# A two-layer gated network on one core: GpSimd's share of a mixer, the order around two seams, and the loads of x

## The chip, the cores and the metric

The kernel runs on one core of a Trainium2 chip. A core has five engines with their own instruction streams: TensorE (PE in the profile, its weight loads PEld), VectorE (DVE), ScalarE (ACT), GpSimd (POOL) and SyncE (SP), which here only issues DMAs. They wait for each other through semaphores that the kernel sets and waits for by hand. The metric is the device time of one execution in microseconds (us); lower is better.

## The reference

The input `x` has 8 batches of 128 channels by 256 positions, and so has the context `ctx`. Two layers follow each other; each has a mixer and a feed-forward, and each adds its result to `x` through a gate:

```python
x = x + jnp.tanh(g_xattn[0]) * _L0_xattn_ref(_layernorm(x, axis=-1), L0_xattn_k, fside_S2_0, ctx_2048, ctx_2048, 8)
x = x + jnp.tanh(g_ffn[0]) * _L0_ffn_ref(_layernorm(x, axis=-1), ...)
x = x + jnp.tanh(g_xattn[1]) * _L1_xattn_ref(ctx_2048, ctx_2048, _layernorm(x, axis=-1), L1_xattn_ssm_kernel, L1_xattn_D, 8)
x = x + jnp.tanh(g_ffn[1]) * _L1_ffn_ref(_layernorm(x, axis=-1), ...)
```

A mixer takes, for each of 16 heads of 8 channels, all 64 products of a channel of one input with a channel of another, convolves each along the 256 positions with the head's kernel, multiplies by the query and sums over one of the two channel indices:

```python
kv = jnp.einsum('bhil,bhjl->bijhl', k_, v_)
y = jnp.fft.irfft(kv_f * kernel_f, n=fft_size)[..., :L]
out = y + kv * D[None, None, None, :, None]
out = jnp.einsum('bijhl,bhil->bjhl', out, q_)
```

In the second layer both factors of the product are `ctx`, and only the query is the normalised `x`. The first feed-forward sends each token to one of 8 experts and adds a shared one; the second has 64 experts of width 64, of which each token uses the 8 with the largest logits, weighted by a softmax, and a shared expert with a sigmoid gate. All of it is in float32.

## The kernel before

**Layout.** Channels or positions lie on the 128 partitions. The work on `x` goes by quarters `q` of two batches: statistics on VectorE (`norm_stats`: `bn_stats` and `bn_aggr` into `mv`), the deviation on GpSimd (`rstd_of`: `ve`, `negmean`, `rstd`, `shift`), normalising on ScalarE into `XN` (`normed_quarter`), turning on TensorE through PSUM, and a copy out of PSUM into `VT` on ScalarE (`turned_one`). Statistics number n = 0 to 3 belong to the four normalisations.

**Start.** SyncE issues x in two halves and ctx in two halves. ScalarE reverses the first half of ctx along the positions into `CR`, VectorE the second (L1050); TensorE turns ctx, the reversed ctx and the normalised x, and the products of the first mixer are made by GpSimd (L557).

**First mixer.** In a loop over heads GpSimd makes products into `KV`, TensorE convolves them as three matmuls with Toeplitz tiles `TW` (L1508 to L1510), VectorE multiplies by the query and sums.

**First feed-forward.** Tokens are written sorted by expert (eight indirect DMAs `xsort` of GpSimd), read back as 15 blocks of 128 tokens, go through their expert (L1600 to L1642 on TensorE, `silu_block` and others on ScalarE), are written to `ysort`, and gathered into `XS` by eight more indirect DMAs of GpSimd (`gather(b)`, L610).

**Second mixer.** Its 32 pieces `g` are 16 heads for each half of the batches. Since ctx is symmetric in its two factors, only 48 of the 64 products are made. GpSimd makes them with two operations (`product1(g)`, L591 and the corner L596). The slots for them are five in `XN`, five in `OT` and ten in `KV`, so that 20 pieces are made while the first feed-forward's blocks run, and the other 12 in the same slots of `KV` once those are convolved. TensorE convolves a piece in six passes (`convolve1(g)`, L1701 to L1703), ScalarE copies it out of PSUM with three copies and completes the 64 (`conv_out(g)`, L835 to L837), VectorE multiplies by the query and sums (`times_query1(g)` L1227, `sums1(g)` L1235). For g below 16 these stand in a row on VectorE, between the gathered tokens' statistics (n = 2) and the statistics n = 3. The pieces of the second half are done one by one inside the steps of the second feed-forward.

**Second feed-forward.** 32 pairs of experts are gone through twice, for the two halves of the tokens, so `g` runs from 0 to 63. Each float32 matrix is taken as a high part, rounded, and a low rest, and each product as three matmuls (`split_product`, L1741 to L1743). A pair has four such products up (12 matmuls) and two down (6 matmuls). The chain of a pair: SyncE loads the raw weights `WR`, ScalarE makes the high part `WH` (`high`, L847), GpSimd the low part `WL` (`low`, L635), TensorE `up`, ScalarE `silu` (L898), VectorE `product` (L1293) and `weighted` (L1299, by each token's weight of that expert from `WB`), ScalarE the high part `HI` (L905), VectorE the low part `LO` (`hidden_low`, L1303), TensorE `down`. All buffers are double. TensorE's `step(g)` is `up(g + 2)` and `down(g)`; ScalarE's is

```python
def step(g, u, k):
    silu(g, u)
    high(0, g + 2, u, 16 * (k + 2))
    high(1, g, u, 16 * (k + 1))
    hidden_high(g, u)
```

The logits and weights of the second half's tokens are made in between steps 18 and 30: TensorE turns the normalised quarters, routes, turns the logits; VectorE finds the maxima (`best`, `kept`), ScalarE makes exponentials (`exps`, L867), VectorE the softmax; the turned weights go to memory (`wtok`, issued by ScalarE, L889), from where `WB` is read.

The order on every engine is the order of the code, written out by hand; nothing else decides it.

## Time and profile before

| | us |
|---|---|
| median of 3 runs | 487.27 (486.68 to 489.42) |
| the profiled execution | 487.75 |
| its span on the core | 485.9 |

| engine | busy us | share of the span |
|---|---|---|
| PE (matmul) | 464.7 | 96% |
| PEld (weight load) | 342.0 | 70% |
| DVE | 330.2 | 68% |
| ACT | 227.7 | 47% |
| POOL | 266.5 | 55% |

The shares are means over the whole span. A stretch in which TensorE is not the busiest engine has its own bound, and there the instruction that ends a wait is what counts: the profile gives, for an instruction with idle time before it, that time and who ended it, in square brackets. A timeline's row may join several instructions of a kind (x2, x4); its duration is then their sum. Matmul rows overlap by their pipeline.

### The profile page before, as it was taken

The numbers are of one execution on the slowest core, as the hardware profiler recorded it, in microseconds if no ns is written. First come the engines' busy times: TensorE is split into PE (matmuls) and PEld (weight loads), VectorE is DVE, ScalarE is ACT, GpSimd is POOL, SyncE is SP. The second block draws the span as 40 slices with busy tenths as digits, with TensorE's granted clock in tenths as the row PEclk, the third lists the DMA queues.
The fourth block names the chain that finished last, engine by engine and source line by source line (L and its number), as shares of the span: only waits on it lengthen the run. The fifth ranks groups of instructions, "written<-read, shape, count | busy, mean of one in ns | idle before, by whom it ended". The sixth has DMA issues, their size and how long they took to land.

```text
span 485.9 us, 7768 instructions
## 1 busy us (share of the span) xinstructions
PE 464.7 (96%) x1993; PEld 342.0 (70%) x1994; DVE 330.2 (68%) x500; ACT 227.7 (47%) x497; POOL 266.5 (55%) x300
## 2 busy tenths in 40 slices
PE   6999999989998996899999999999999999999995
PEld 3644454545566995668888888777888888888883
DVE  3689983322223698569999986766777677777763
ACT  3510006413332887555555555564554555555551
POOL 4587422794003895726565658545666555555550
PEclk8999999989999999899999999999999999999999
DMA  7099660222222630135556553435655655555441
GB/s 237 8 305 358 243 195 2 78 63 77 86 65 76 176 98 0 43 121 155 164 158 163 156 164 110 153 100 149 181 176 154 194 162 162 162 162 161 159 123 43
DMA packets 51602, 67.33 MB, mean 139 GB/s; under 512 B 6682, under 2 KB 32186, under 8 KB 51580
## 3 DMA queue, kind: packets, MB, share of 16 engines
q1 hardware_dynamic: 42608, 54.94, 37.9%
q10 hardware_dynamic: 8204, 10.03, 6.0%
q0 software_dynamic: 768, 2.10, 1.4%
q8 instruction: 10, 0.16, 0.1%
q14 instruction: 12, 0.10, 0.1%
HBM read 60.72 MB, written 6.32 MB: 138 GB/s over the span
## 4 chain that ended last, share of the span: by engine, by line
PE 79%; DVE 8%; issue 5%; POOL 3%; DMA 2%; ACT 1%; DVEq 0%; POOLq 0%; ACTq 0%
PE PS L1741 16%; PE PS L1743 16%; PE PS L1742 16%; PE PS L1624 6%; PE PS L1510 3%; PE PS L1509 3%; PE PS L1508 3%; PE PS L1642 3%; DVE Y L1227 2%; PE PS L1405 2%; DVE OT L1235 2%; PE PS L1470 2%; POOL xsort L582 1%; PE PS L1415 1%; POOL WL L635 1%
## 5 line engine op out<-in xcount | busy, mean ns | idle before, releaser
L635 POOL TENSOR_TENSOR WL<-WR,WH 128x256 fp32r<-128x256 f32 (+1 forms) x128 | 153.5, 1219 | 117.5 <-ACT WH L847 117.5
L1741 PE MATMUL PS<-XH,WH 128*128 128x512 f32 x256 | 101.1, 395 | 1.7 <-POOL WL L635 1.5
L1743 PE MATMUL PS<-XH,WL 128*128 128x512 f32 x256 | 99.7, 390 | 0.0
L1742 PE MATMUL PS<-XL,WH 128*128 128x512 f32 x256 | 99.6, 389 | 0.0
L1299 DVE TENSOR_TENSOR TK<-SI,WB 128x512 f32<-128x512 f32 x62 | 81.5, 1315 | 6.5
L905 ACT ACTIVATE HI<-TK 128x512 fp32r<-128x512 f32 x64 | 40.5, 633 | 88.6 <-DVE TK L1299 87.6
L847 ACT ACTIVATE WH<-WR 128x256 fp32r<-128x256 f32 (+1 forms) x128 | 65.0, 522 | 14.6 <-PE PS L1743 14.6
L1303 DVE TENSOR_TENSOR LO<-TK,HI 128x512 fp32r<-128x512 f32 x64 | 45.1, 704 | 32.2 <-ACT HI L905 32.2
L1293 DVE TENSOR_TENSOR SI<-SI,PS 128x512 f32<-128x512 f32 x64 | 43.6, 681 | 20.3 <-ACT SI L898 20.2
L1741 PEld LDWEIGHTS PS<-XH,WH 128*128 128x128 f32 x256 | 48.1, 188 | 13.0 <-POOL WL L635 2.6
L1743 PEld LDWEIGHTS PS<-XH,WL 128*128 128x128 f32 x256 | 48.1, 188 | 10.2
L1742 PEld LDWEIGHTS PS<-XL,WH 128*128 128x128 f32 x256 | 48.1, 188 | 10.0 <-issue 0.2
L1741 PE MATMUL PS<-HI,WH 128*128 128x512 f32 x128 | 50.0, 390 | 1.0 <-DVE LO L1303 1.0
L1743 PE MATMUL PS<-HI,WL 128*128 128x512 f32 x128 | 49.9, 390 | 0.0
L1742 PE MATMUL PS<-LO,WH 128*128 128x512 f32 x128 | 49.8, 389 | 0.0
L898 ACT ACTIVATE SI<-PS 128x512 f32<-128x512 f32 x64 | 38.1, 596 | 21.1 <-PE PS L1743 20.6
L686 ACT ACTIVATE XN<-X,shift,rstd 128x256 f32<-128x256 f32 x32 | 17.3, 594 | 50.1 <-POOL shift L551 50.0
L557 POOL TENSOR_TENSOR KV<-VT,CRT 128x1024 f32 (+1 forms) x16 | 30.9, 1947 | 10.3 <-PE PS L1510 5.6
L1227 DVE TENSOR_TENSOR Y<-Y,VT 128x512 f32<-128x512 f32 x32 | 32.4, 1014 | 0.0
L1624 PE MATMUL PS<-GU,XBT 128*128 x60 | 30.6, 638 | 0.8 <-ACT XBT L790 0.8
L1189 DVE TENSOR_TENSOR HB<-SG,PS 128x256 f32<-128x256 f32 x15 | 6.3, 422 | 36.7 <-ACT SG L798 36.7
L610 POOL DMA_INDIRECT XS<-ysort,sloti x8 | 7.9, 991 | 39.5 <-DMA ysort<-YB 37.6
(208 smaller groups left out, 716.6 us busy)
## 6 DMA issues: line engine op xcount, KB each, us to landing
WR<-w SPq DMA_DIRECT2D x64, 256.0 KB, 2.7
WB<-wtok SPq DMA_DIRECT2D x124, 128.0 KB, 2.8
WR<-w SPq DMA_DIRECT2D x64, 128.0 KB, 2.4
GU<-gu ACTq DMA_DIRECT2D x8, 512.0 KB, 9.7
CRT<-kp1d SPq DMA_DIRECT2D x10, 256.0 KB, 3.8
TW<-kp SPq DMA_DIRECT2D x16, 128.0 KB, 5.8
DN<-dn ACTq DMA_DIRECT2D x8, 256.0 KB, 9.6
xsort<-zero ACTq DMA_DIRECT2D x1, 1920.0 KB, 10.8
```

The lines of the kernel that those rows point to most:

```text
L635: pool.tensor_tensor(WL[:, u, w], WR[:, u, w], WH[:, u, w].bitcast(F32), ALU.subtract).then_inc(s_wl[part], 1)
L847: act.activation(WH[:, u, w], WR[:, u, w], ACT.Copy).then_inc(s_wh[part], 1)
L898: act.activation(SI[:, u, :], bank(2 * u), ACT.Silu).then_inc(s_si, 1)
L905: act.activation(HI[:, u, :], TK[:, u, :], ACT.Copy).then_inc(s_hi, 1)
L1227: dve.tensor_tensor(pairs(Y1[:, g % H, :]), pairs(Y1[:, g % H, :]), over_j(half_head(VT, g // H, g % H), ROWS), ALU.mult).then_inc(s_z[1], 1)
L1293: dve.tensor_tensor(SI[:, u, :], SI[:, u, :], bank(2 * u + 1), ALU.mult).then_inc(s_mul, 1)
L1299: dve.tensor_tensor(TK[:, u, :], SI[:, u, :], WB[:, u, :], ALU.mult).then_inc(s_tw, 1)
L1303: dve.tensor_tensor(LO[:, u, :], TK[:, u, :], HI[:, u, :].bitcast(F32), ALU.subtract).then_inc(s_lo, 1)
L1624: last = pe.matmul(bank(4 + par), XBT[:, par, k, :], GU0[:, bass.ds(e, 1), k, :].rearrange("p o f -> p (o f)"), start=k == 0, stop=k == LT ...
L1741: pe.matmul(dst, high, xh, start=start, stop=False)
L1742: pe.matmul(dst, high, xl, start=False, stop=False)
L1743: return pe.matmul(dst, low, xh, start=False, stop=stop)
```

## The change

- **Slots.** The spare slots are 14 (in `XN`, `VT` and `OT`) instead of ten, with the ten in `KV` 24: 24 pieces are made ahead and 8 later. GpSimd waits for `shared_gu` before the first, since `VT` is still read until then.
- **Head 0.** Piece 0 is convolved into PSUM bank 6 before the first feed-forward's blocks and copied out by ScalarE between the blocks' first turns and their first silu.
- **Deviations.** VectorE makes `negmean`, so GpSimd's `rstd_of` has three operations instead of four. Of the gathers, four stand before the first deviation of n = 2, one before the second, three behind it. The third quarter's statistics are made behind head 4, and its deviation behind GpSimd's products of pieces 24 and 25.
- **Shared heads.** The products by the query of heads 3, 7 and 11 are GpSimd's.
- **Start.** x is issued in four quarters, each with its own semaphore; VectorE reverses the second half of ctx between its first and its second copy of `VT`.
- **Seam behind the stage.** Four pieces instead of three are convolved behind the turning back; ScalarE normalises the first quarter of n = 3 between the pieces 30 and 31.
- **Second logits.** TensorE turns and routes one step later, VectorE's `best` and `kept` come one step later, and ScalarE does the silu and high parts of pair 25 ahead of `exps(1)`. SyncE issues the store of the weights, and waits for it.
- **Tail.** Both last `up` come before the last four `down`; ScalarE does both last silus first, VectorE both last products and weightings before the two low parts.

A few semaphores are joined (`ffn0`, `late`). Without context lines, with the parts that only move a function or rename a semaphore left out:

```diff
@@ -43,2 +43,3 @@
-SPARE = 5
-MADE = 2 * SPARE + KVS
+SPARE = 14
+MADE = SPARE + KVS
+SHARED_HEADS = (3, 7, 11)
@@ -136,5 +137,9 @@
-            if g < 2 * SPARE:
-                t = XN if g < SPARE else OT
-                t = t[:, :, :].rearrange("p a c -> p (a c)")
-                return t[:, ROWS * SYM * (g % SPARE):ROWS * SYM * (g % SPARE + 1)]
-            return KVH[:, g % KVS, :]
+            if g < SPARE:
+                t, k = ((XN, 0), (XN, 384), (VT, 0), (VT, 384), (XN, 768), (VT, 768), (OT, 0), (OT, 384), (XN, 1152),
+                        (VT, 1152), (VT, 1536), (XN, 1536), (OT, 1024), (OT, 1408))[g]
+                return t[:, :, :].rearrange("p a c -> p (a c)")[:, k:k + ROWS * SYM]
+            return KVH[:, (g - SPARE) % KVS, :]
+        def conv_bank(g):
+            return CBANK[g % 4] if g else 6
...
+        s_zp = sem("times_query1_by_gpsimd")
@@ -384,4 +390,5 @@
-            for name, dst, src in (("x", X, x_n), ("ctx", CN, c_n)):
-                for half in range(2):
-                    b = slice(4 * half, 4 * half + 4)
-                    sp.dma_start(dst[:, b, :], src[:, b, :]).then_inc(s_in[name + str(half)], 16)
+            for q in range(4):
+                sp.dma_start(X[:, two(q), :], x_n[:, two(q), :]).then_inc(s_in[f"x{q}"], 16)
+            for half in range(2):
+                b = slice(4 * half, 4 * half + 4)
+                sp.dma_start(CN[:, b, :], c_n[:, b, :]).then_inc(s_in[f"ctx{half}"], 16)
@@ -481,0 +489,6 @@
+            def store_weights(n):
+                sp.wait_ge(s_wts, n + 1)
+                sp.dma_start(wtok[:, 512 * n:512 * n + 512], WTS[:, 512 * n:512 * n + 512]
+                             ).then_inc(s_in[f"wtok{n}"], 16)
+                sp.wait_ge(s_in[f"wtok{n}"], 16)
@@ -500 +513 @@
-            sp.wait_ge(s_in["wtok0"], 16)
+            store_weights(0)
@@ -511 +524 @@
-            sp.wait_ge(s_in["wtok1"], 16)
+            store_weights(1)
@@ -542 +555 @@
-                    pool.wait_ge(s_var[n], 2 * q + 2)
+                    pool.wait_ge(s_var[n], 3 * q + 2)
@@ -547,2 +560 @@
-                    pool.tensor_scalar(negmean[:, b], mv[:, b, 0], -1.0, None, ALU.mult).then_inc(s_ve[n], 1)
-                    pool.wait_ge(s_ve[n], 2 * q + 2)
+                    pool.wait_ge(s_ve[n], q + 1)
@@ -550,0 +563 @@
+                    pool.wait_ge(s_var[n], 3 * q + 3)
@@ -601,0 +615 @@
+            pool.wait_ge(s_shgu, 2)
@@ -614 +628,8 @@
-            for b in range(5):
+            def times_query1(g):
+                pool.wait_ge(s_y1, 3 * g + 3)
+                pool.wait_ge(s_tv[2], 2)
+                pool.tensor_tensor(pairs(Y1[:, g, :]), pairs(Y1[:, g, :]), over_j(half_head(VT, 0, g), ROWS),
+                                   ALU.mult).then_inc(s_zp, 1)
+            for b in range(4):
@@ -617 +638 @@
-            gather(5)
+            gather(4)
@@ -619 +640 @@
-            for b in range(6, B):
+            for b in range(5, B):
@@ -621 +641,0 @@
-            rstd_of(2, (2,))
@@ -624 +644,9 @@
-            for g in range(MADE, 2 * H):
+            times_query1(SHARED_HEADS[0])
+            for g in range(MADE, MADE + 2):
+                product1(g)
+            times_query1(SHARED_HEADS[1])
+            rstd_of(2, (2,))
+            for g in range(MADE + 2, MADE + 4):
+                product1(g)
+            times_query1(SHARED_HEADS[2])
+            for g in range(MADE + 4, 2 * H):
@@ -752,3 +780,3 @@
...
@@ -806,0 +835,13 @@
+            def conv_out(g):
+                act.wait_ge(s_conv[1], g + 1)
+                if g >= H:
+                    act.wait_ge(s_red[1], g + 1 - H)
+                y, full = bank(conv_bank(g), ROWS * SYM), Y1[:, g % H, :]
+                act.activation(rows_of(full, PAIRS)[:, :, 0:HALF * HEAD], lower(y), ACT.Copy).then_inc(s_y1, 1)
+                act.activation(pairs(full)[:, :, HALF:HEAD, HALF:HEAD], corner(y), ACT.Copy).then_inc(s_y1, 1)
+                act.activation(pairs(full)[:, :, HALF:HEAD, 0:HALF],
+                               lower(y).rearrange("p a (i j) -> p a j i", i=HALF)[:, :, HALF:HEAD, :], ACT.Copy
+                               ).then_inc(s_y1, 1)
@@ -808,0 +850 @@
+            conv_out(0)
...
-                act.wait_ge(s_wts, n + 1)
-                act.dma_start(wtok[:, 512 * n:512 * n + 512], WTS[:, 512 * n:512 * n + 512]
-                              ).then_inc(s_in[f"wtok{n}"], 16)
@@ -917 +943 @@
-            for g in range(5):
+            for g in range(1, 5):
@@ -925 +951 @@
-            for g in range(7, 14):
+            for g in range(7, 18):
@@ -928 +954 @@
-            for g in range(14, 16):
+            for g in range(18, 20):
@@ -931 +957 @@
-            for g in range(16, H + 8):
+            for g in range(20, H + 8):
@@ -933 +959 @@
-            act.wait_ge(s_in["ws1"], 16)
+            act.wait_ge(s_in["late"], 32)
@@ -946,3 +972,4 @@
-            for g in range(2 * H - 2, 2 * H):
-                conv_out(g)
-            normed_half(3, 0)
+            conv_out(2 * H - 2)
+            normed_quarter(3, forward, 0)
+            conv_out(2 * H - 1)
+            normed_quarter(3, forward, 1)
@@ -972 +999,4 @@
-            steps(24, 26)
+            steps(24, 25)
+            silu(25, 1)
+            high(0, 27, 1, 16 * 14)
+            high(1, 25, 1, 16 * 13)
@@ -973,0 +1004 @@
+            hidden_high(25, 1)
@@ -996,0 +1028 @@
+            for g in range(2 * NP1 - 2, 2 * NP1):
@@ -1025,0 +1058,3 @@
+                    dve.wait_ge(s_var[n], 3 * q + 2)
+                    dve.tensor_scalar(negmean[:, two(q)], mv[:, two(q), 0], -1.0, None, ALU.mult
+                                      ).then_inc(s_var[n], 1)
@@ -1034 +1069 @@
-            norm_stats(0, lambda q: dve.wait_ge(s_in["x" + str(q // 2)], 16))
+            norm_stats(0, lambda q: dve.wait_ge(s_in[f"x{q}"], 16))
@@ -1038 +1073,5 @@
-            v_out_of_psum((0, 1))
+            v_out_of_psum((0,))
+            dve.wait_ge(s_in["ctx1"], 16)
+            dve.tensor_copy(CR[:, 4:8, :, :], CN[:, 4:8, :].rearrange("c b (t m) -> c b t m", t=LT)[:, :, :, ::-1]
+                            ).then_inc(s_rev[1], 1)
+            v_out_of_psum((1,))
@@ -1049,3 +1087,0 @@
-            dve.wait_ge(s_in["ctx1"], 16)
-            dve.tensor_copy(CR[:, 4:8, :, :], CN[:, 4:8, :].rearrange("c b (t m) -> c b t m", t=LT)[:, :, :, ::-1]
-                            ).then_inc(s_rev[1], 1)
@@ -1222 +1258 @@
-            norm_stats(2, gathered, (0, 1, 2))
+            norm_stats(2, gathered, (0, 1))
@@ -1225,0 +1262,2 @@
+                if g in SHARED_HEADS:
+                    return
@@ -1231 +1269,4 @@
-                dve.wait_ge(s_z[1], g + 1)
+                if g in SHARED_HEADS:
+                    dve.wait_ge(s_zp, SHARED_HEADS.index(g) + 1)
+                else:
+                    dve.wait_ge(s_z[1], g + 1 - sum(h < g for h in SHARED_HEADS))
@@ -1234 +1275 @@
-                    dve.wait_ge(s_conv[1], 2 * SPARE)
+                    dve.wait_ge(s_conv[1], 8)
@@ -1243,0 +1285,2 @@
+                if g == 4:
+                    norm_stats(2, gathered, (2,))
@@ -1366 +1409 @@
-            steps(23, 24)
+            steps(23, 25)
@@ -1368 +1411 @@
-            steps(24, 25)
+            steps(25, 26)
@@ -1370 +1413 @@
-            steps(25, 27)
+            steps(26, 27)
@@ -1394 +1437 @@
-            with dve.Fori(19, NP1) as i:
+            with dve.Fori(19, NP1 - 1) as i:
@@ -1396,0 +1440,5 @@
+            for g in range(2 * NP1 - 2, 2 * NP1):
+                product(g, g % 2)
+                weighted(g, g % 2, NP1 - 1)
+            for g in range(2 * NP1 - 2, 2 * NP1):
+                hidden_low(g, g % 2)
...
@@ -1647,0 +1695,15 @@
+            def convolve1(g):
+                y = conv_bank(g)
+                pe.wait_ge(s_T[1][g % TWS // 2], 16 * (g // TWS + 1) + (16 * H // GROUP if g % TWS < 8 else 0))
+                pe.wait_ge(s_kv[1], 2 * g + 2)
+                if g >= 4:
+                    pe.wait_ge(s_y1, 3 * (g - 3))
+                t, kv = toeplitz_slot(g), product_slot(g)
+                near, far = t[:, 0, 0:P], t[:, 0, P:2 * P]
+                n = 4 * SYM
+                early, late = kv[:, 0:n], kv[:, n:2 * n]
+                pe.matmul(PS[:, y, 0:n], near, early, start=True, stop=True)
+                pe.matmul(PS[:, y, n:2 * n], near, late, start=True, stop=False)
+                pe.matmul(PS[:, y, n:2 * n], far, early, start=False, stop=True).then_inc(s_conv[1], 1)
@@ -1651,0 +1714 @@
+            convolve1(0)
@@ -1675,0 +1739 @@
+            pe.wait_ge(s_y1, 3)
...
@@ -1811 +1860 @@
-            for g in range(7):
+            for g in range(1, 7):
@@ -1817 +1866 @@
-            for g in range(9, 16):
+            for g in range(9, 20):
@@ -1821 +1870 @@
-            for g in range(16, 2 * H - 3):
+            for g in range(20, 2 * H - 4):
@@ -1824 +1873 @@
-            for g in range(2 * H - 3, 2 * H):
+            for g in range(2 * H - 4, 2 * H):
...
@@ -1856 +1905 @@
-            steps(18, 21)
+            steps(18, 22)
@@ -1858,2 +1906,0 @@
-            steps(21, 22)
-            route_half(2)
@@ -1860,0 +1908,2 @@
+            route_half(2)
+            steps(23, 24)
@@ -1862 +1911 @@
-            steps(23, 26)
+            steps(24, 26)
@@ -1873 +1922 @@
-            with pe.Fori(19, NP1 - 1) as i:
+            with pe.Fori(19, NP1 - 2) as i:
@@ -1876,0 +1926,2 @@
+                up(g, g % 2, 1)
+            for g in range(2 * NP1 - 4, 2 * NP1):
```

What this does to the order, at three places. First GpSimd's stream at the second mixer's beginning, from the gathers on (`XS<-ysort,sloti`), before:

```order
L610 DMA XS<-ysort,sloti 128x256 x5
L546 TENSOR_SCALAR ve<-mv 128x2
L547 TENSOR_SCALAR negmean<-mv 128x2
L549 TENSOR_TENSOR rstd<-ve,neghalf 128x2
L551 TENSOR_TENSOR shift<-negmean,rstd 128x2
L610 DMA XS<-ysort,sloti 128x256
L546 TENSOR_SCALAR ve<-mv 128x2
L547 TENSOR_SCALAR negmean<-mv 128x2
L549 TENSOR_TENSOR rstd<-ve,neghalf 128x2
L551 TENSOR_TENSOR shift<-negmean,rstd 128x2
L610 DMA XS<-ysort,sloti 128x256 x2
L546 TENSOR_SCALAR ve<-mv 128x2
```

and after (`Y<-Y,VT` is a head's product by the query):

```order
L624 DMA XS<-ysort,sloti 128x256 x4
L559 TENSOR_SCALAR ve<-mv 128x2
L561 TENSOR_TENSOR rstd<-ve,neghalf 128x2
L564 TENSOR_TENSOR shift<-negmean,rstd 128x2
L624 DMA XS<-ysort,sloti 128x256
L559 TENSOR_SCALAR ve<-mv 128x2
L561 TENSOR_TENSOR rstd<-ve,neghalf 128x2
L564 TENSOR_TENSOR shift<-negmean,rstd 128x2
L624 DMA XS<-ysort,sloti 128x256 x3
L632 TENSOR_TENSOR Y<-Y,VT 128x512
L604 TENSOR_TENSOR KV<-CN 128x8x32
L609 TENSOR_TENSOR KV<-CN 128x8x16
```

One gather of 128 x 256 has moved from ahead of each deviation to behind it, every deviation lacks its `negmean`, and the third deviation no longer stands right behind the gathers: a product by the query and the pieces 24 and 25 come first.

Second, ScalarE around the exponentials of the second logits, before, from pair 25's hidden part on:

```order
L905 ACTIVATE HI<-TK 128x512
L867 ACT_TABLE_LOAD
L867 ACTIVATE ex<-ex 128x256
L868 ACTIVATE exs<-LG 128x4
L898 ACT_TABLE_LOAD
L898 ACTIVATE SI<-PS 128x512
L847 ACTIVATE WH<-WR 128x512
```

and after, from pair 25's silu on:

```order
L924 ACTIVATE SI<-PS 128x512
L876 ACTIVATE WH<-WR 128x512
L876 ACTIVATE WH<-WR 128x256
L896 ACT_TABLE_LOAD
L896 ACTIVATE ex<-ex 128x256
L897 ACTIVATE exs<-LG 128x4
L931 ACTIVATE HI<-TK 128x512
L924 ACT_TABLE_LOAD
L924 ACTIVATE SI<-PS 128x512
```

Pair 25's silu and both high parts (128x512 for pair 27's up, 128x256 for pair 25's down) stand ahead of the first table load, and pair 25's hidden part behind the exponentials. The second table load stands ahead of pair 26's silu in both.

Third, ScalarE's tail, the last two pairs, before:

```order
L898 ACTIVATE SI<-PS 128x512
L847 ACTIVATE WH<-WR 128x256
L905 ACTIVATE HI<-TK 128x512
L898 ACTIVATE SI<-PS 128x512
L847 ACTIVATE WH<-WR 128x256
L905 ACTIVATE HI<-TK 128x512
L985 ACTIVATE OT<-PS 128x512
```

and after:

```order
L924 ACTIVATE SI<-PS 128x512 x2
L876 ACTIVATE WH<-WR 128x256
L931 ACTIVATE HI<-TK 128x512
L876 ACTIVATE WH<-WR 128x256
L931 ACTIVATE HI<-TK 128x512
L1016 ACTIVATE OT<-PS 128x512
```

Both silus come first, then high part and hidden part for each pair.

## Rows read from the trace of the kernel before

**Rows 1.** The page: chain that ended last, by engine.

```profile
PE 79%; DVE 8%; issue 5%; POOL 3%; DMA 2%; ACT 1%; DVEq 0%; POOLq 0%; ACTq 0%
```

**Rows 2.** Windows: length, busy us of PE, PEld, DVE, ACT, POOL, clock, DMA.

```profile
166.00:187.30 21.30, 19.41 (x121) 18.93 (x120) 21.18 (x32) 18.48 (x76) 18.66 (x28) 1.00 0.32 92
320.00:340.00 20.00, 18.34 (x80) 14.01 (x79) 12.49 (x18) 11.89 (x22) 8.75 (x8) 1.00 0.41 120
475.00:480.00 5.00, 4.03 (x18) 2.93 (x17) 2.07 (x3) 1.65 (x3) 0.80 (x1) 1.00 0.00 0
10.00:13.00 3.00, 3.00 (x14) 2.41 (x14) 1.69 (x7) 2.79 (x5) 2.43 (x8) 0.50 0.71 245
```

**Rows 3.** Start: timeline (start, us, engine, instruction, idle before); ctx's issues.

```profile
5.68 0.75 DVE L1022 BATCH_NORM_STATS2 stt<-X 128x6 f32<-128x256 f32 x2 [5.68 <-DMA X<-x]
...
11.33 0.83 PEld L1405 LDWEIGHTS PS<-K,CN 128*128 128x128 f32 x4 [0.53 <-DMA CN<-ctx]
...
13.34 0.69 DVE L1031 COPY VT<-PS 128x512 f32<-128x512 f32 x1 [1.62 <-PE PS L1405]
...
15.08 0.69 DVE L1050 COPY KV<-CN 128x1024 f32<-128x1024 f32 x1
...
15.82 0.42 PEld L1405 LDWEIGHTS PS<-K,KV 128*128 128x128 f32 x4 [0.58 <-DVE KV L1050]
...
18.18 7.67 POOL L557 TENSOR_TENSOR KV<-VT,CRT 128x1024 f32<-128x1024 f32 x4 [4.68 <-DVE VT L1031]
...
L387 SPq DMA_DIRECT2D CN<-ctx x2: 499/722/946, 1.8 to 2.3; - x2
...
DMA to landing us min/median/max: 9.5/9.9/10.3
```

**Rows 4.** Timeline around the first feed-forward's first block.

```profile
96.60 0.63 POOL L591 TENSOR_TENSOR XN<-CN 128x256 f32<-128x256 f32 x1
97.17 0.41 POOL L596 TENSOR_TENSOR XN<-CN 128x128 f32<-128x128 f32 x1
...
100.17 0.89 PE L1600 MATMUL PS<-K,XB 128*128 128x128 f32 x4 [1.09 <-DMA XB<-xsort]
...
104.89 0.38 ACT L798 ACTIVATE SG<-PS 128x256 f32<-128x256 f32 x1 [3.40 <-PE PS L1624]
```

**Rows 5.** Timeline of the second mixer's beginning, GpSimd, ScalarE, VectorE.

```profile
158.90 0.23 POOL L546 TENSOR_SCALAR ve<-mv 128x2 f32<-128x2 f32 x1
...
160.67 1.09 POOL L610 DMA_INDIRECT XS<-ysort,sloti  x1 [0.15 <-issue]
...
163.49 1.09 ACT L686 ACTIVATE XN<-X,shift,rstd 128x256 f32<-128x256 f32 x2
...
165.96 1.29 DVE L1227 TENSOR_TENSOR Y<-Y,VT 128x512 f32<-128x512 f32 x2
```

**Rows 6.** Timeline, VectorE's product and GpSimd's corner product of one head each.

```profile
170.16 0.86 DVE L1227 TENSOR_TENSOR Y<-Y,VT 128x512 f32<-128x512 f32 x1
...
170.44 0.84 POOL L596 TENSOR_TENSOR KV<-CN 128x128 f32<-128x128 f32 x1
```

**Rows 7.** Timeline, ScalarE after the second mixer's first half.

```profile
193.47 1.09 ACT L686 ACTIVATE XN<-X,shift,rstd 128x256 f32<-128x256 f32 x2 [0.49 <-POOL shift L551]
```

**Rows 8.** Timeline around the second logits' exponentials, ScalarE, GpSimd, TensorE.

```profile
319.79 1.28 ACT L867 ACT_TABLE_LOAD   x1
...
324.11 2.41 POOL L635 TENSOR_TENSOR WL<-WR,WH 128x512 fp32r<-128x512 f32 x2 [5.92 <-ACT WH L847]
...
325.42 0.50 PE L1741 MATMUL PS<-XH,WH 128*128 128x512 f32 x1 [1.07 <-POOL WL L635]
...
339.60 0.50 PE L1741 MATMUL PS<-XH,WH 128*128 128x512 f32 x1 [0.26 <-POOL WL L635]
```

**Rows 9.** Timeline of the tail, ScalarE and TensorE.

```profile
475.02 0.60 ACT L898 ACTIVATE SI<-PS 128x512 f32<-128x512 f32 x1 [1.30 <-PE PS L1743]
...
478.67 0.47 PE L1741 MATMUL PS<-HI,WH 128*128 128x512 f32 x1 [0.97 <-DVE LO L1303]
```

46 lines of the change are left out of this document (11 added, 35 removed).

## The prediction

> **What bounds the kernel now.** I read the chain that ended last first: TensorE holds 79% of it, VectorE 8%, GpSimd 3% [rows 1]. So a part that leaves TensorE's work alone can only gain where TensorE waits. The windows say where: in 166.00 to 187.30 us VectorE is busy 21.18 of 21.30 us, the only long stretch that is not TensorE's (the second mixer's first half, 16 heads); in 320 to 340 us TensorE misses 1.66 of 20 us; in 475 to 480 us it misses 0.97 us [rows 2]. The fourth place is the start, where nothing can run before x and ctx have landed [rows 3]. The change touches these four. I number heads and expert pairs as the code does (`g`).
>
> **Start.** The first statistics begin at 5.68 us, when half of x has landed; quarters start them earlier, and the negative mean moves from GpSimd to VectorE. But this gain ends at a wait: TensorE's fourth step waits for ctx until 11.33 us, ScalarE's reversal of ctx comes right after it. ctx is issued at 1.78 and about 2.33 us and takes 9.5 and 10.3 us, so it lands at 11.28 and 12.6 us [rows 3]. The same bytes precede it after the change, so I leave both landings where they are. What does gain is the second reversal (L1050, 0.69 us): VectorE does it at 15.08 us between two products, and TensorE waits 0.58 us for it. Moved to 12.6 us it stands in an idle stretch of VectorE (it waits 1.62 us for TensorE there), and everything behind it is earlier by 0.61 us, its step; GpSimd's first product, at 18.18 us, follows VectorE's last copy. TensorE's own chain gains the 0.34 to 0.4 us that it waited. Bounds: if the two further x issues (about 0.47 us each) push ctx's landing by their length, it is +0.95 - 0.4, a loss of about 0.5; if TensorE's clock no longer falls (it was granted 0.50 from 10 to 13 us, level 1.2 of 2.4 GHz, after waiting for the first normalised x), perhaps 1.0. I take **-0.45**. The first mixer's loop behind it is TensorE's without a gap, and passes this on.
>
> **First feed-forward, head 0 ahead of the blocks.** TensorE waits 1.09 us for the sorted tokens until 100.17 us; a head's convolution is six passes, 0.975 us. Its product is ready at 97.58 us: GpSimd has finished its eight scatters at 96.60 [rows 4], and the wait added there (`shared_gu`, TensorE's work of 95.4 us) is over by then; queued behind it are only GpSimd's other products, wanted at 155 us. ScalarE's three copies (0.75 us) fall in the 3.4 us before its first silu. So it costs nothing, at most 0.1 if cover is short and 0.98 without cover. Making 24 instead of 20 products ends at 119 us; GpSimd is then idle until 152.8. The negative means in the second normalisation cost VectorE about 0.2 us per quarter and save GpSimd 0.3; TensorE is busy with its filler matmuls in that stretch: 0, from -0.1 to +0.3.
>
> **Seam.** GpSimd's gather of 160.67 us (1.09 us long) and the fifth one stood ahead of the two deviations. Now one of them stands between, and the first deviation starts when its variance is there, 158.6 instead of 158.90 us, and is 0.3 us shorter. The second: deviation one ends at 159.9, a gather 161.1, then 0.3 + 0.8 + 0.2 gives 162.6 us for ScalarE's normalising instead of 163.49 [rows 5]. ScalarE and TensorE are one head further (head 0 is done), so the turned quarter is out at 165.1 and VectorE starts the heads at 165.15 instead of 165.96: 0.8 earlier. The third quarter's statistics, which before ended at that same 165.96, are then put behind head 4.
>
> VectorE's stage, worked through in order. A pair of product and sum takes 0.60 + 0.60 = 1.20 us alone and 1.38 us when GpSimd computes. The lines of 170 us show why: VectorE's product takes 0.86 instead of 0.68, and GpSimd's corner product 0.84, that took 0.41 at 97.17 us with VectorE idle [rows 4, 6]: the two wait for each other. The Trainium skill ("SBUF — State Buffer", section "SBUF: two separate sides") has a rule that speaks against this change: whichever of a GpSimd operation and a VectorE operation with two SBUF inputs starts first has the port pair for its whole length, and the other one fully blocks. By that rule the trace agrees in kind; taken at its full length behind a sum, each of the three moved products would hold VectorE up in the way of rival (d), 1.4 instead of 0.4 us in all, and the gain would be 2.0 instead of 3.0 us. Before: 21.2 us for 32 operations. After: 13 products and 16 sums are 29 x 0.60 = 17.4; the moved statistics 1.9 + 0.2 = 2.1; eight products of GpSimd are left there, two of them beside the statistics, six at 0.18 = 1.1; GpSimd's own three: I size them from 1.92 us for 1024 columns [rows 3] and 0.63 for 256 [rows 4] as 0.63 + 256 x 1.68 ns = 1.06 us; one of them meets VectorE's product and holds it about 0.4. Sum 21.0, ending at 186.1 against 187.15: **-1.05** with the 0.8 in it. VectorE waits for none of the three: they end at about 168.4, 173.6 and 178.8, and are wanted at 169.3, 175.9 and 180.5.
>
> Not all of this arrives. Behind the stage stand four heads' convolutions instead of three (3.9 instead of 2.9 us), and ScalarE puts one head's copies between the two normalisings. The second of these starts at 192.65 by my count, instead of 193.47 [rows 7]: ScalarE busy with head 31, not the deviation, is late. I take **-0.8**; ends -1.3 (all that the earlier start and shorter deviations offer) and +0.3 (ScalarE's backlog: normalising quarter 2 waits for GpSimd until 175.2, with ten heads' copies, 0.78 us each, behind it, and TensorE waits for that quarter ahead of head 20).
>
> **Second logits.** At 319.79 us ScalarE loads the exponential's table (1.28 us), and comes back with another load; pair 26's silu and the high parts of weights stand behind both. GpSimd therefore idles 5.92 us until 324.11, and TensorE 1.07 us until 325.42; then 0.26 at 339.60 for the same reason, with two small gaps between [rows 8]. Now the silu and both high parts of pair 25 and 27 go ahead of the load. Worked through: VectorE's maxima end at 316.7; ScalarE has pair 25's three copies out at 315.5, the load 316.8, exponentials 317.3, the hidden part 318.8, the load back 320.1, silu 320.6, high part 321.1, low part 322.4. TensorE wants that at 324.0: 1.6 us of slack where it was 1.07 late. In exchange TensorE turns the quarter a step (4.1 us) later, so ScalarE waits 1.0 us at 303.3 and 0.5 to 1.0 at 309; its silus there have 3 us of slack. Around 332.7 I still get a gap of 0.3 us (the shared silu ahead of a high part). ScalarE gives its store of the weights to SyncE, which takes away 0.47 + 0.1 us at 336.6, and so the 0.26. SyncE then waits about 2.6 us for the landing, from about 338.7; behind it are the loads of pair 34, wanted 5 us later. Of 1.66 + 0.2 for restarts 0.4 stays: about -1.45 by the sum; I take **-1.3**, from -0.2 (the gap only moves) to -1.7.
>
> **Tail.** After the last up matmul comes a chain of silu, product, weighting, high and low part, 475.02 to 478.53 us, covered by two downs (2.7 us): TensorE waits 0.97 [rows 9]. Now both ups come first, at 473.46, and three downs (4.1 us) are left beside the chain. But buffers come free late: ScalarE's high part of pair 62 waits for down 60 (474.99), hidden part until 475.95, low part 476.67, so down 62 starts at 476.8 instead of 476.2, and down 63 ends at 479.8 instead of 480.3: **-0.45**, from -0.1 to -1.1 (all of the gap).
>
> **Sum.** 0.45 + 0.8 + 1.3 + 0.45 = 3.0 us. The profiled execution took 487.75 us with a span of 485.9, so 484.75 and 482.9 for one like it. It lies 0.48 above the median of the runs, 487.27; against that, **484.3 us**.
>
> **Rivals.**
> (a) The gap at 320 us only moves: the later turn holds ScalarE up at 303 and 309, and the return load stands ahead of pair 26. For it: GpSimd waits for ScalarE in every step. Against: at least 1.6 us of slack in my count. Gain 1.7: 485.6.
> (b) The seam's gain is lost in ScalarE's queue (normalising at 175.2, four heads behind the stage). For it: ScalarE was busy 18.5 of the 21.3 us. Gain 2.2: 485.1.
> (c) More than forecast: the clock stays up at the start and the products meet no VectorE product. Gain 4.0: 483.3.
> (d) Slower: the two engines wait for each other, three times. A product of GpSimd of length D that starts with VectorE's sum holds VectorE's next product back by D - 0.60. The cost is 3 x (D - 0.60) instead of the 0.4 above, so the gain is 3.4 - 3 x (D - 0.60): 2.0 at 1.06 us, nothing from D = 1.73 on. For it: GpSimd's corner product took 2.1 times its time when VectorE met it [rows 4, 6]; at 2.2 us the change loses 1.4 us, 488.7. Against it: GpSimd's products of 1024 columns took 1.92 us, and these have 512 [rows 3].
>
> **Chances.** Forecast 0.50, (a) 0.16, (b) 0.12, (c) 0.13, (d) 0.09. 0.5% is 2.4 us, about what a measurement tells from no change. The forecast lies 0.6 us beyond it: four fifths of it are faster (0.40), all of (c), a third of (b), an eighth of (a): 0.59. Slower by that much are two thirds of (d): 0.06. The rest 0.35. Range: a gain of 4.5 to 0.5, 482.8 to 486.8 us.
>
> **What would show it.** Right: the first statistics before 5 us, ctx waited for until 11.3; GpSimd's first product at 17.6; VectorE's heads a stage of about 21 us that ends 1.5 us earlier than now (0.45 of it from the start); GpSimd's three products 1.0 to 1.3 us; no wait for WL of 0.9 us or more near 320 us; TensorE's last gaps summing to about 0.6. Wrong: ctx landing after 12 us; VectorE waiting for GpSimd before a sum; ScalarE idle ahead of quarter 2 for more than 2 us with TensorE idle beside it; a new TensorE wait at pair 26 to 30.

## The result, and the profile after

The changed kernel takes **482.52 us** (median of 10 runs, 481.56 to 484.16) against 487.08 us of the kernel before in the same comparison. The ratio is 0.9906, 95% interval 0.9886 to 0.9926: faster by 4.6 us, where 3.0 was forecast. The sign was right, and so was the class held likeliest (faster by more than 0.5%). The range, which ended at 482.8 us, was not: the time lies 0.3 us below it. The profiled execution took 482.74 us with a span of 480.9, which is 5.0 us less than the one before.

The chain that ended last, by engine, in the page of the changed kernel, answers to [rows 1]. Its shares add to 67%, so only their order can be read: TensorE, then VectorE.

```profile
PE 53%; DVE 6%; issue 3%; POOL 2%; ACT 2%; DMA 1%; DVEq 0%; POOLq 0%; ACTq 0%
```

The stretches of [rows 2] in the changed kernel, as windows (length, busy us and instructions of PE, PEld, DVE, ACT, POOL, granted clock, DMA share, GB/s), and two more, behind TensorE's waits at 100 and at 193 us:

```profile
10.00:13.00 3.00, 1.70 (x9) 1.66 (x9) 2.51 (x11) 2.20 (x5) 2.21 (x6) 0.64 0.84 270
101.00:104.00 3.00, 2.62 (x8) 1.26 (x8) 0.01 (x1) 1.48 (x6) 3.00 (x7) 1.00 0.26 87
164.00:185.30 21.30, 18.46 (x114) 17.89 (x112) 21.20 (x36) 16.91 (x71) 18.46 (x23) 1.00 0.32 88
194.00:197.00 3.00, 2.47 (x14) 1.36 (x13) 0.53 (x3) 1.37 (x4) 2.81 (x3) 1.00 0.37 87
300.00:340.00 40.00, 39.95 (x184) 32.34 (x183) 31.19 (x51) 23.89 (x48) 24.36 (x20) 1.00 0.47 139
470.00:475.00 5.00, 4.28 (x19) 3.10 (x17) 2.52 (x4) 1.88 (x4) 1.53 (x2) 1.00 0.00 0
```

The two added ones in the kernel before:

```profile
101.00:104.00 3.00, 2.64 (x5) 1.18 (x5) 0.00 (x0) 0.39 (x2) 3.00 (x7) 0.63 0.30 87
194.00:197.00 3.00, 2.39 (x8) 1.50 (x9) 1.69 (x2) 1.64 (x4) 2.64 (x3) 0.50 0.08 8
```

Three things stand in these lines. VectorE's stage is as full as before (21.20 of 21.30 us busy). The second logits have lost all of their gaps (0.05 us idle in 40, where the kernel before had 1.66). And twice in the kernel before, but not after, TensorE ran at the lower of its two levels, 1.2 of 2.4 GHz: its busy time is the same in 101 to 104 us, for 5 matmuls instead of 8.

The four places of the prediction in the changed kernel's timelines. The start (beside [rows 3]):

```profile
11.34 1.11 PE L1453 MATMUL PS<-K,CN 128*128 128x128 f32 x4 [1.30 <-DMA CN<-ctx]
...
16.05 0.69 DVE L1066 COPY VT<-PS 128x512 f32<-128x512 f32 x1 [0.85 <-PE PS L1453]
...
18.55 5.76 POOL L570 TENSOR_TENSOR KV<-VT,CRT 128x1024 f32<-128x1024 f32 x3 [5.63 <-DVE VT L1066]
```

ctx lands at 11.3 us as forecast, but GpSimd's first product starts at 18.55 us, not at 17.6. The second normalisation, for which nothing was forecast, has a wait that the kernel before had not:

```profile
78.20 0.66 PE L1453 MATMUL PS<-K,XN 128*128 128x128 f32 x4 [0.32 <-ACT XN L714]
```

VectorE's stage, with GpSimd's three heads (L632), the VectorE product that met one of them, and TensorE's wait for the third quarter:

```profile
165.94 1.65 POOL L632 TENSOR_TENSOR Y<-Y,VT 128x512 f32<-128x512 f32 x1 [0.46 <-DVE OT L1276]
...
171.87 1.26 POOL L632 TENSOR_TENSOR Y<-Y,VT 128x512 f32<-128x512 f32 x1
...
177.64 1.72 POOL L632 TENSOR_TENSOR Y<-Y,VT 128x512 f32<-128x512 f32 x1
...
172.17 1.52 DVE L1265 TENSOR_TENSOR Y<-Y,VT 128x512 f32<-128x512 f32 x1
...
176.11 0.63 PE L1453 MATMUL PS<-K,XN 128*128 128x128 f32 x4 [2.09 <-ACT XN L714]
```

And the tail (beside [rows 9]): the last but one low part takes 0.87 us beside a product of GpSimd, and TensorE waits 0.72 us for it instead of 0.97.

```profile
470.74 0.80 POOL L663 TENSOR_TENSOR WL<-WR,WH 128x256 fp32r<-128x256 f32 x1 [5.09 <-ACT WH L876]
...
471.22 0.87 DVE L1346 TENSOR_TENSOR LO<-TK,HI 128x512 fp32r<-128x512 f32 x1 [0.28 <-ACT HI L931]
...
472.23 0.47 PE L1790 MATMUL PS<-HI,WH 128*128 128x512 f32 x1 [0.72 <-DVE LO L1346]
```

### The profile page after: what moved, and what is told of

It is laid out like the page before. It is cut to its first block, busy times and chain, and to the rows that moved or that the text cites. A ratio compares the mean times of both kernels' runs of the same rounds, so it can differ in the third digit from the quotient of the medians.

```text
span 480.9 us, 7779 instructions
## 1 busy us (share of the span) xinstructions
PE 459.8 (96%) x1993; PEld 340.7 (71%) x1994; DVE 332.1 (69%) x513; ACT 226.8 (47%) x497; POOL 264.9 (55%) x287
## 4 chain that ended last, share of the span: by engine, by line
PE 53%; DVE 6%; issue 3%; POOL 2%; ACT 2%; DMA 1%; DVEq 0%; POOLq 0%; ACTq 0%
PE PS L1790 17%; PE PS L1792 16%; PE PS L1791 16%; DVE OT L1276 2%; DVE Y L1265 2%; POOL WL L663 2%; DMA XS<-ysort,sloti 1%; PE PS L1518 1%; PE PS L1588 1%; ACT XN L714 1%; PE PS L1453 1%; POOL XS L624 0%; POOL XL L669 0%; PE PS L1893 0%; DVE keep L1315 0%
## 5 line engine op out<-in xcount | busy, mean ns | idle before, releaser
L1346 DVE TENSOR_TENSOR LO<-TK,HI 128x512 fp32r<-128x512 f32 x64 | 46.4, 725 | 31.6 <-ACT HI L931 31.5
L1265 DVE TENSOR_TENSOR Y<-Y,VT 128x512 f32<-128x512 f32 x29 | 30.1, 1041 | 3.8 <-ACT VT L736 3.8
L1671 PE MATMUL PS<-GU,XBT 128*128 x60 | 28.7, 603 | 0.7 <-ACT XBT L818 0.7
L1790 PEld LDWEIGHTS PS<-HI,WH 128*128 128x128 f32 x128 | 24.0, 188 | 6.1 <-POOL WL L663 1.1
```

The lines of the kernel that those rows point to most:

```text
L1265: dve.tensor_tensor(pairs(Y1[:, g % H, :]), pairs(Y1[:, g % H, :]), over_j(half_head(VT, g // H, g % H), ROWS), ALU.mult).then_inc(s_z[1], 1)
L1346: dve.tensor_tensor(LO[:, u, :], TK[:, u, :], HI[:, u, :].bitcast(F32), ALU.subtract).then_inc(s_lo, 1)
L1790: pe.matmul(dst, high, xh, start=start, stop=False)
```

## How two profiles were compared

One pair of profiles misleads here, as the experiments showed. So the kernel was cut at instructions that all kernels have (first Toeplitz matmul, first turned block, first convolution behind the blocks, VectorE's first product of the second mixer, first turning back, low parts 0, 19, 39 and 61 of the hidden layer), and each stage was taken from every profile in which it is as in one of the two kernels: four built on the kernel before, twelve on the changed one. Runs also carry their own mean granted clock. Of the kernel before, 30 of 91 timed runs had 0.993 or more and a median of 485.77 us; the other 61 had 487.44. Of the changed one 6 of 10 had it, with 481.84 us; the other four 483.43. So the median of the runs at 0.993 or more is given beside the ratios, as "at the same clock"; with few runs it is rough (about 0.5 us). Where 17 or 18 matmuls of ones stand at the start, these runs have clocks of 0.994 to 0.999, and the comparison is no longer quite at one clock.

## The experiments

**b_fill100.** Is it the clock behind the wait at 100 us?

```diff
             pe.wait_ge(s_shh, 4)
+            keep_warm(6, 4)
```

> The kernel before with four matmuls of ones (0.21 us each, result unused) in TensorE's wait for the sorted tokens near 100 us; nothing else is changed, no head is moved. Theory C (the wait of 1.09 us lets TensorE's clock fall, and head 0 ahead of the blocks gained by keeping it up): the granted clock stays 1.00 from 101 to 104 us, where it was 0.63; the first eight expert matmuls take 3.7 us as in the changed kernel instead of 5.4; the blocks end about 1.2 us earlier and so does the kernel: 0.997 to 0.998 of before. Rival M (the changed kernel gained there because head 0's 0.98 us of convolution stood in the wait instead of at the second mixer's beginning): the matmuls of ones move no work, so the clock may do what it likes and the time stays within 0.2 us of before.

Measured: 0.9997 (0.9975 to 1.0019). Its profile has clock 1.00 from 101 to 104 us and eight expert matmuls in 3.69 us, as theory C said, and the first convolution at 153.67 instead of 155.36 us. Of the 2.35 us that the blocks became shorter, 0.7 is not the clock's but the loop's, as the experiments below show. The span of the profile is 1.1 us shorter than before's: 0.6 us were lost at the start and 0.7 ahead of VectorE's heads, and a fall at 186 us (eight turns in 1.97 us) has taken the place of the one at 194 us. The timed runs gain nothing, 0.3 us at the same clock, though their interval (1.2 us faster to 0.9 slower) has room for part of it. So the clock does cost what was said where it falls; that filling this one wait makes the kernel faster is not shown.

**b_fill191.** The same at the other place.

```diff
+            keep_warm(1, 6)
             turn_normed_half(3, 0, 6)
```

> The kernel before with six matmuls of ones (1.3 us) ahead of the turning of the first quarter behind the second mixer's first half, where TensorE waited 1.78 and then 0.92 us near 192 us. Theory C (in the changed kernel the fourth convolution behind the stage left 0.81 us of that wait, and so the clock did not fall): granted clock 1.00 from 194 to 197 us where it was 0.50, the first router matmuls 1.0 instead of 1.9 us, logits and everything behind them 1.2 to 1.4 us earlier, 0.997 of before. Rival (the 1.3 us that the changed kernel gained between the second normalised quarter and the logits come from ScalarE's order, quarter 0 between the heads 30 and 31): no change.

Measured: 0.9998 (0.9981 to 1.0016). The clock holds at 194 us and fell at 102 us. From the second turned quarter to the first low part it takes 16.9 us; the kernel before, with the fall, 17.9. Again no gain in the timed runs. Both theories missed: one fall costs about 1 us there, but one filler does not decide how many a run has.

**a_head0_back** and **a_h0back_shift3.** Head 0 behind the blocks again; and the same with as many matmuls ahead of the block loop as head 0 has, at the start.

```diff
-            convolve1(0)
...
-            for g in range(1, 7):
+            for g in range(7):
                 convolve1(g)
```

```diff
-            keep_warm(0, WARM_START)
+            keep_warm(0, WARM_START + 3)
```

> The changed kernel with head 0 convolved and copied out behind the first feed-forward's blocks again, all else as changed. Theory C: TensorE waits 1.0 to 1.5 us near 99.4 us, its clock falls to 0.5 behind that, the first eight expert matmuls take 5.4 us, the blocks end 1.2 us later than in the changed kernel, and up to 0.98 us more is lost at the second mixer's beginning, where one head more stands ahead of the two turns: 1.2 to 2.2 us slower than the changed kernel, 0.993 to 0.995 of before. Rival M (only work was moved): blocks at the same time, at most 0.98 us slower, 0.991 to 0.9925 of before.

> The changed kernel with head 0 put back behind the blocks, and three matmuls of ones more at the start (17 instead of 14): as many matmuls as head 0's are, ahead of the block loop as in the changed kernel, but no work moved and the wait of 1.1 us near 99.5 us left open. Four pairs of blocks in the loop take 6.30 us each in the kernel before, in it with the filler at 191 us and in the changed one with head 0 put back, and 6.13 us in all nine others. Theory P (what decides is how many instructions of TensorE stand ahead of the loop): 6.13 us, 0.7 us over the stage, so that 0.7 of the 1.8 us that putting head 0 back cost at the same clock was not head 0's. Rival (head 0, or a filled wait, decides): 6.30 us.

Measured: 0.9952 (0.9934 to 0.9970) and 0.9921 (0.9896 to 0.9946). In neither profile did the clock fall at 101 us, with TensorE waiting 1.12 and 1.08 us. This is the timeline and the window of a_h0back_shift3:

```profile
99.60 0.83 PE L1646 MATMUL PS<-K,XB 128*128 128x128 f32 x4 [1.08 <-DMA XB<-xsort]
...
101.00:104.00 3.00, 3.00 (x8) 1.33 (x8) 0.42 (x1) 0.38 (x1) 3.00 (x7) 1.00 0.31 87
```

The first run's time lies where theory C put it (1.8 us slower than the changed kernel at the same clock; 0.7 us in the profiles), but not for its reason. What differs is the loop over the blocks: its pairs take 6.30 us with head 0 put back, and 6.13 with the three matmuls added at the start, while the wait is open in both. TensorE at the loop's return, in the kernel before:

```profile
119.06 1.03 PE L1642 MATMUL PS<-DN,HBT 128*128 x4
120.06 1.98 PE L1624 MATMUL PS<-GU,XBT 128*128 x4
```

and in the changed one:

```profile
117.82 1.03 PE L1689 MATMUL PS<-DN,HBT 128*128 x4
118.69 1.94 PE L1671 MATMUL PS<-GU,XBT 128*128 x4
```

From one group to the next it is 1.00 us and 0.87, and the next group takes 1.98 and 1.94: 0.17 us per turn of the loop, less than a row shows as idle. Over the loop's four turns it makes 0.7 us. The runs at 0.993 or more of a_h0back_shift3 have a median of 481.73 us, those of a_start18 below, with the start's clock held too but head 0 ahead, 481.79: no gain of head 0's shows there either.

**b_shift4.** The number of matmuls ahead of the loop alone, on the kernel before.

```diff
-            keep_warm(0, WARM_START)
+            keep_warm(0, WARM_START + 4)
```

> The kernel before with four more matmuls of ones at the very start, where TensorE waits for the first normalised x anyway; it only puts every later instruction of TensorE four matmuls further on, as the four of the filler at 100 us did for those behind them. In the profiles the pairs of expert blocks take 6.31 us where nothing stands ahead of them (the kernel before, and the changed one with head 0 put back) and 6.14 us where head 0 or the filler does: 0.7 us over the stage. Theory P (where the loop's instructions lie decides): with the shift the pairs take 6.14 us, the stage from the first turned block to the last gate is 0.7 us shorter, the kernel 0.7 us faster at the same clock. Theory W (a stage that TensorE enters with a wait of 1.1 us behind it runs in another rhythm): 6.31 us as before, no change.

Measured: 0.9969 (0.9940 to 0.9997), a kernel 1.5 us faster (0.1 to 2.9) by four matmuls of ones. The loop's pairs take 6.13 us: theory P. The clock held at the start too, and the first Toeplitz matmul came at 19.82 instead of 20.63 us. Windows of this profile, the start and a fall behind TensorE's wait for VectorE's stage, where the kernel before had none:

```profile
10.00:15.00 5.00, 4.45 (x33) 3.53 (x34) 4.48 (x12) 3.71 (x7) 3.55 (x10) 1.00 0.44 150
185.00:189.00 4.00, 3.94 (x18) 3.94 (x18) 2.62 (x8) 0.29 (x2) 0.58 (x3) 0.59 0.02 4
```

**a_late3.** Three convolutions behind the turning back instead of four.

```diff
-            for g in range(20, 2 * H - 4):
+            for g in range(20, 2 * H - 3):
...
-            for g in range(2 * H - 4, 2 * H):
+            for g in range(2 * H - 3, 2 * H):
```

> The changed kernel with three heads' convolutions instead of four behind the turning back, the fourth ahead of it. Theory C: TensorE's wait for the first normalised quarter grows from 0.81 to 1.8 us, the clock falls to 0.5 from about 192.5 us, the router matmuls take 1.9 instead of 1.0 us, and the kernel is 1.2 to 1.4 us slower than the changed one, 0.993 to 0.994 of before. Rival (the fourth convolution only fills a wait, and nothing hangs on it): within 0.2 us of the changed kernel, 0.990 to 0.991.

Measured: 0.9934 (0.9911 to 0.9958), but at the same clock 482.05 us in two runs against 481.84, and in the profile no fall at 194 us behind waits of 1.18 and 1.31 us. Theory C is not borne out here; a fall at 177 to 181 us, which it did not speak of, made VectorE's stage 1.6 us longer. What the fourth convolution is worth stays open.

**a_no_shared.** All products by the query on VectorE.

```diff
-SHARED_HEADS = (3, 7, 11)
+SHARED_HEADS = ()
...
-            times_query1(SHARED_HEADS[0])
```

> The changed kernel with all 16 products by the query on VectorE again. The profile of the changed kernel shows that the three shared ones took GpSimd 1.65, 1.26 and 1.72 us, where I had 1.06, and that VectorE's product beside one took 1.52 instead of 0.68 us. Theory E (the engines shut each other out, so sharing earns less than it moves): VectorE's stage is 21.4 us now and becomes 21.9 to 22.5, the kernel 0.5 to 1.1 us slower, 0.991 to 0.993 of before. Rival (it is worth its full 3 x 0.6 us): 1.8 us slower, 0.9945. Rival (worth nothing): same as the changed kernel.

Measured: 0.9989 (0.9961 to 1.0016), 484.89 us at the same clock, 3.0 us slower than the changed kernel. The stage takes 22.73 us instead of 21.42, inside neither theory's figure (theory E came nearer), and behind it stands what none of the three expected, TensorE's wait and a clock at half: eight turns in 1.97 us, where the changed kernel has

```profile
185.38 1.09 PE L1588 MATMUL PS<-K,OT 128*128 128x128 f32 x8 [0.84 <-DVE OT L1276]
```

and a_no_shared

```profile
187.02 1.97 PE L1585 MATMUL PS<-K,OT 128*128 128x128 f32 x8 [3.15 <-DVE OT L1273]
```

So three products of GpSimd, slower than on VectorE and in its way once, still save 1.3 us of the stage. The other 1.7 us of the 3.0 lie outside it. In the profile the stretch from the turning back to low part 0 is 3.9 us longer, with the clock at half for 6.8 us; how much of this there is without a fall is not shown.

**a_order_back** and **a_store_back.** ScalarE's order around the exponentials as before; and ScalarE issuing the store.

```diff
-            steps(24, 25)
-            silu(25, 1)
-            high(0, 27, 1, 16 * 14)
-            high(1, 25, 1, 16 * 13)
+            steps(24, 26)
             exps(1)
-            hidden_high(25, 1)
```

```diff
                 act.activation(WTS[:, 512 * n:512 * n + 512], ...).then_inc(s_wts, 1)
+                act.wait_ge(s_wts, n + 1)
+                act.dma_start(wtok[:, 512 * n:512 * n + 512], ...)
```

> The changed kernel with ScalarE's order around the second logits' exponentials as before (pair 25's silu, high parts and hidden part ahead of them in the ordinary step), TensorE and VectorE a step later as changed. If the order on ScalarE is what closed TensorE's gaps: a wait of about 1 us for a low part of weights returns near 320 us and most of the 2.2 us between low part 19 and low part 39 of the hidden layer is lost, 1.2 to 2.2 us slower than the changed kernel. If the later turning closed them: no wait there, within 0.3 us of the changed kernel.

> The changed kernel with the store of the token weights issued by ScalarE again. ScalarE's order around the exponentials gave 1.8 of the 2.2 us that the stretch from low part 19 to low part 39 became shorter; if the store gave the rest, a wait of 0.26 us for a low part of weights returns near 335 us and the stretch takes 90.1 to 90.3 instead of 89.8 us. If it gave nothing: 89.8 us and no wait.

Measured: 0.9960 (0.9934 to 0.9986) and 0.9929 (0.9899 to 0.9958). From low part 19 to 39 it takes 91.65 and 90.34 us, where the changed kernel takes 89.83 and the one before 91.99. The waits came back where they were expected, in a_order_back

```profile
321.38 2.42 POOL L663 TENSOR_TENSOR WL<-WR,WH 128x512 fp32r<-128x512 f32 x2 [5.80 <-ACT WH L876]
...
322.70 0.50 PE L1786 MATMUL PS<-XH,WH 128*128 128x512 f32 x1 [0.94 <-POOL WL L663]
```

and in a_store_back

```profile
331.33 0.34 ACTq L915 DMA_DIRECT2D wtok<-WTS  x1
...
334.31 0.50 PE L1790 MATMUL PS<-XH,WH 128*128 128x512 f32 x1 [0.27 <-POOL WL L660]
```

The order gives 1.8 us, the store 0.5: together all of the 2.2 us, within 0.2. This part is shown; whether the order would do it without TensorE's later turning, which both runs keep, was not tried.

**a_gather5** and **a_refill_late.** Why did the fourth gather land late? Five gathers in a row; and the Toeplitz refill one convolution later.

```diff
-            for b in range(4):
+            for b in range(5):
                 gather(b)
             rstd_of(2, (0,))
-            gather(4)
```

```diff
-                sp.wait_ge(s_conv[1], g + 2 - TWS)
+                sp.wait_ge(s_conv[1], g + 2 - TWS + (g == TWS))
```

> The changed kernel with five gathers ahead of the first deviation, none between the two (before, five and one). The fourth gather's tokens came 3.73 us after its issue in the changed kernel, where a deviation follows it, and 3.04 us in the one before, where a fifth gather follows at once. Theory G (a gather lands late when no other follows it at once): the fourth lands 0.7 us earlier again, VectorE's second statistics too, GpSimd's second deviation is done 0.5 to 0.9 us earlier and VectorE's heads start by as much earlier: 0.5 us faster than the changed kernel, 0.989 to 0.990 of before. Rival: the landing is the same with or without a follower, the first deviation stands 1.2 us later, and nothing is won.

> The changed kernel with SyncE's first refill of two Toeplitz slots held back for one convolution more. In all profiles so far the fourth gather's tokens come 2.8 to 3.0 us after its issue where that refill is issued 0.95 us behind it (the kernels in which head 0 isn't ahead), and 3.5 to 4.1 us where it is issued 0.02 us ahead of it (those in which it is). Theory T (the refill's transfer is what delays the gather): with the refill 0.95 us later again the fourth gather lands after 2.7 to 3.1 us, GpSimd's second deviation ends 0.5 to 0.9 us earlier, VectorE's heads start 10.0 us after the first convolution instead of 10.5, 0.5 us faster than the changed kernel. Rival: the gather comes 3.7 us after its issue whatever the refill does.

Measured: 0.9919 (0.9880 to 0.9957) and 0.9934 (0.9906 to 0.9963). With five gathers in a row the fourth still came after 4.05 us: theory G fell. With the refill later it came after 2.73 us. The changed kernel, GpSimd's fourth gather, VectorE's use of it, SyncE's refill:

```profile
154.71 0.95 POOL L624 DMA_INDIRECT XS<-ysort,sloti  x1 [0.30 <-issue]
...
158.44 0.48 DVE L1256 SCALAR_TENSOR_TENSOR X<-XS,gt,X 128x256 f32<-128x256 f32 x1 [1.29 <-DMA XS<-ysort,sloti]
...
154.68 2.32 SPq L420 DMA_DIRECT2D TW<-kp1d  x2
```

The same in a_refill_late:

```profile
155.82 0.95 POOL L624 DMA_INDIRECT XS<-ysort,sloti  x1 [0.30 <-issue]
...
158.55 0.48 DVE L1256 SCALAR_TENSOR_TENSOR X<-XS,gt,X 128x256 f32<-128x256 f32 x1 [0.35 <-DMA XS<-ysort,sloti]
...
156.77 1.35 SPq L420 DMA_DIRECT2D TW<-kp1d  x2
```

Over all 16 profiles it is without exception: refill 0.94 to 0.96 us behind the gather, used after 2.69 to 3.04 us (8 profiles); refill 0.01 to 0.03 us ahead of it, after 3.53 to 4.05 us (8 profiles). VectorE's heads start 9.65 us behind the first convolution instead of 10.5: theory T, which had 10.0. That the kernel as a whole is faster by this alone is not shown. Its runs are not (0.9934), and its profile has a fall of the clock at 176 to 180 us that took 0.7 of the 0.9 us back.

**a_negmean_pool.** The second normalisation's negative mean on GpSimd again.

```diff
+                    if n == 1:
+                        pool.tensor_scalar(negmean[:, b], mv[:, b, 0], -1.0, None, ALU.mult).then_inc(s_ve[n], 1)
```

> The changed kernel with the negative mean of the second normalisation (ahead of the first feed-forward) made by GpSimd again, the others by VectorE. In six profiles with it on VectorE the stretch from the first Toeplitz matmul to the first turned block takes 79.98 to 80.06 us, in four with it on GpSimd 79.54 to 79.63. If it is the negative mean: 79.6 us, 0.4 us faster than the changed kernel. Rival (head 0's convolution ahead of that block is what makes the difference): still 80.0.

Measured: 0.9927 (0.9901 to 0.9953). The stretch took 80.2 us, against the theory, because TensorE waited 0.36 us between 40 and 60 us in this profile. But the wait of 0.32 us at the third turned quarter is gone, and from the first turned quarter to the last router turn it takes 8.16 us instead of 8.54. In a_all3, with the same edit, the whole stretch takes 79.65. So 0.4 us is the negative mean's; in the timed runs it does not show.

**a_start18** and **a_all3.** The changed kernel with four more matmuls of ones at the start; and with this, the refill and the negative mean together.

```diff
-            keep_warm(0, WARM_START)
+            keep_warm(0, WARM_START + 4)
```

> The changed kernel with 18 instead of 14 matmuls of ones at the start. In the kernel before these four bridged TensorE's wait for x (granted clock 1.00 from 10 to 15 us, where all others have 0.50 to 0.69), the first Toeplitz matmul started at 19.82 instead of 20.63 us, and the blocks took 44.43 instead of 45.2 us. Here TensorE waits for ctx too, 1.30 us until 11.34 us. If the clock holds: first Toeplitz matmul at 19.8 to 20.2 us, 0.4 to 0.8 us faster. If the wait for ctx lets it fall again: 20.6 us, no gain. Place of the loop's instructions: the blocks, 44.5 us now with three matmuls of head 0 ahead of them, could go back to 45.2 with four more; then the two add to nothing.

> The changed kernel with all three: refill held back, the second normalisation's negative mean on GpSimd, 18 matmuls of ones at the start. If the three add, 0.5 + 0.4 + 0.5 = 1.4 us faster than the changed kernel, 0.9875 of before; if the start's matmuls put the block loop into the slow rhythm, 0.7 us less of that.

Measured: 0.9899 (0.9867 to 0.9930) and **0.9880** (0.9850 to 0.9910), 481.05 us, the lowest median here, though its interval overlaps that of the changed kernel; its four runs at 0.993 or more have 480.41 us (clocks of 0.994 to 0.999) against 481.84. Its profile has a span of 478.3 us: first Toeplitz matmul at 19.66 us and 9.65 us to VectorE's heads, as in their own experiments, and 79.65 us to the blocks. For a_start18 the first Toeplitz matmul comes 0.9 us earlier in the profile, but its runs at 0.993 or more have 481.79 us against 481.84: that the kernel as a whole gains by it is not shown. The start's window in a_start18, against 0.66 for the granted clock in the changed kernel's:

```profile
10.00:15.00 5.00, 3.57 (x31) 3.37 (x32) 4.48 (x14) 4.20 (x9) 2.21 (x6) 1.00 0.53 170
```

TensorE does 31 matmuls in that window in 3.57 us of busy time, where the changed kernel does 20 in 3.70, and waits for ctx all the same (1.50 us, until 11.43).

## Why the prediction was right or wrong

Point by point, with the clock at its upper level in the stages compared (but for the start, where it fell once in both profiles):

| step | forecast | measured |
|---|---|---|
| start, to the first Toeplitz matmul | -0.45 | 0.0 |
| to the first turned block | 0 | +0.4 |
| the blocks | 0 | -0.7 |
| first convolution to VectorE's heads | -0.8 | -0.6 (11.2 before, mean of four; 10.5 after) |
| VectorE's stage | -0.25 | +0.15 (21.25 to 21.4) |
| behind it, to low part 0 | +0.25 | +0.2 |
| second logits | -1.3 | -2.2 |
| tail | -0.45 | -0.2 |
| sum | -3.0 | -2.95 |

That the two sums agree is luck: the terms make up for each other. Two of them failed toward a faster kernel, and for both the cause is shown: the second logits, sized at 1.3 us, gave 2.2, and the blocks, put at nothing, gave 0.7. The start (0.45 forecast, 0.0 measured), the second normalisation, the stage and the tail took as much back. What is left is 1.6 us of the 4.6 (between 0.7 and 2.6 by the interval), which stand in no stage of the table. The clock does not account for most of it. At 0.993 or more the two kernels differ by 3.9 us, below it by 4.0, so the different share of runs with falls makes at most about 0.6 us. About 1 us stays open. The profile of the changed kernel took 482.74 us, 0.9 more than the median of the runs at its clock, so the table is read from an execution slower than most; which stage that is in is not known.

- **The clock was priced at the start only** ("if TensorE's clock no longer falls"). The first-feed-forward step said "so it costs nothing", and the seam had no term for it. The profile of before has two falls, at 101 and 194 us; they cost 1.7 us (53.45 us for the blocks in a_head0_back without one, 55.2 with) and about 1.0 us. That TensorE's busy share stays high while it is slow is why [rows 2] did not show it. So the 5.0 us between the two profiled spans hold 2.7 us of falls. The timed runs of the two kernels differ far less in it. Their mean clocks are 0.9914 and 0.9916; 30 of 91 of the kernel before have 0.993 or more, 6 of 10 of the changed one, and 33 of 78 of its eight variants with 14 matmuls of ones at the start. The four profiles on the kernel before have five falls between 100 and 200 us; eleven on the changed one (a_no_shared, with two, apart) have three. That the change makes falls rarer is possible, and not shown: neither filler gained, and which wait a fall follows differs from run to run.
- **The blocks** ("Making 24 instead of 20 products ends at 119 us", and else nothing): 0.7 us, and not by head 0 but by how many matmuls stand ahead of the loop. Shown by b_shift4 and a_h0back_shift3. Taken apart from this, head 0 ahead of the blocks was worth what was forecast, nothing that the profiles show: from the first turned block to VectorE's heads it takes 63.3 us with it and, in a_h0back_shift3, without it.
- **Second logits**: mechanism right, the term mis-sized, 1.3 for 2.2, and beyond its bound of 1.7. The sum had 1.66 us of idle time and 0.2 for restarts, less 0.4 for gaps that would stay, and the bound was the idle time alone. But the first matmul behind a gap takes 0.47 to 0.50 instead of 0.39 us, so the four gaps cost 2.1; and no gap stayed, the one expected near 332.7 included.
- **Start**: "everything behind it is earlier by 0.61 us" failed. The first statistics began at 5.20 us, not before 5. VectorE's reversal did move, to 12.77 us, but TensorE, with its clock at 0.50 from about 11 to 14 us, was later at each turn, and VectorE's next copy waited for it until 16.05. The term that mattered was the one left as a bound: where the clock held, in five profiles, the first Toeplitz matmul came at 19.6 to 19.8 us. All four kernels with 17 or 18 matmuls of ones at the start are among them, of the twelve with 14 only a_store_back. With the clock held in both, the kernel before has 19.82 us (b_shift4) and those on the changed one 19.60 to 19.79, so the forecast 0.45 is not there either.
- **Seam**: the heads' start gained 0.6 of the 0.8, by another way. The second deviation was not earlier (the refill, moved by head 0 onto the fourth gather, cost 0.9); what went is the wait for the sixth batch of tokens, since the third quarter's statistics no longer stand ahead of the heads. That wait made the four start 10.6 to 11.7 us behind the first convolution; in the profile of before, with 10.6, it cost nothing. There the chain that ended last goes through TensorE's convolutions until 165.3 us; in the changed kernel, with one head fewer to convolve, it goes through the fourth gather, 3.31 us from 154.71 on. The prediction followed GpSimd's queue there, and not what SyncE issues at the same moment.
- **VectorE's stage**: three products took 1.65, 1.26 and 1.72 us, not 1.06, and one held VectorE's product 0.84 us, not 0.4; nothing was won on the stage against before. The Trainium skill ("SBUF — State Buffer", section "SBUF: two separate sides") has the later of the two operations wait for the earlier one's end. By that rule, the trace agrees: GpSimd's of 171.87 us ends at 173.13, and VectorE's of 172.17 at 173.69, one length of its own (0.6 us) behind it. Rival (d) had this mechanism; with one meeting instead of three its price was not reached, and without the three products the stage is 1.3 us longer.
- **Negative means**: "0, from -0.1 to +0.3" for the second normalisation: +0.4. The filler did not cover the third turned quarter.
- **Rivals.** (a) fell: no wait was left at 320 us. (b) is borne out in part, the seam gave 0.25 instead of 0.8 us over its three rows. One of the signs of being wrong did come, ScalarE idle for 2.04 us ahead of quarter 2 and TensorE for 2.09 beside it, until 176.11 us, but VectorE was busy throughout and the stage lost nothing by it. (c), at 483.3 us, is nearest to the time, but neither of its conditions was met in the profile.
- **Tail**: -0.2 for -0.45. The low part that TensorE waits for takes 0.87 instead of 0.69 us; GpSimd's product now stands beside it, which is the likely cause and was not tried.

## What to carry to other kernels

Before pricing what a filled wait gains, read the granted clock in windows of a few us behind every wait of TensorE, not its busy time. Before giving a remainder to the clock, compare the two kernels among runs of the same granted clock: here that left 3.9 of 4.6 us. Move an instruction, and look what every queue, SyncE's too, now does at the moments of the transfers that end a wait. With effects of 1 us, cut several kernels' profiles at common instructions, and compare the stages: the spread of the untouched ones tells what a pair of profiles can show.

## What the runs showed of the hardware

- The granted clock fell to 0.50 for 3.4 to 6.8 us at a time: at the start in 11 of 16 profiles, and later behind some waits of TensorE of 0.9 to 3.2 us, not behind others as long (1.08 and 1.12 us near 100 us, 2.09 us at 176 us in the changed kernel). The same wait did and did not lead to a fall in kernels that do not differ there.
- A loop of TensorE took 6.30 or 6.13 us for two blocks, in 3 and 13 of 16 kernels, by no more than the number of matmuls ahead of it (none added: slow; three, four and seven added: fast; head 0's convolution counts as three). Why is not shown. The Trainium skill ("Runtime: NRT & Kernel Launch", section "Instruction fetch mechanics") says that a taken branch costs a fetch where its target is outside the pages of instructions that are held; no run here shows that this is it.
- The tokens of a gather by GpSimd were used about 0.9 us later where a 256 KB refill was issued at the moment of the gather's start (3.53 to 4.05 us after it) than where the refill came 0.95 us behind it (2.69 to 3.04).
- GpSimd's product of 128 x 512 took 1.26 to 1.72 us beside a busy VectorE.
